# A recommendation tower on one core: the end in batch halves and row tiles, three fill-in matmuls after unit 0's replicas, stores of units 7 to 14 at other places in ScalarE's loop

### What does this kernel compute?

```python
B, F, D = 512, 24, 16                        # samples, tables, embedding width
e = stack([tbl_f[ids[:, f]] for f in range(24)], axis=1)     # [512, 24, 16]
Xk = e
for W in (W0, W1, W2):                       # a cross layer with 64 outputs, three times
    Wr = W.reshape(24, H_prev, 64)           # H_prev = 24, 64, 64
    Xk = einsum('bfd,bhd,fho->bod', e, Xk, Wr)
    outs.append(Xk.sum(axis=2))              # [512, 64]
h = concatenate(outs + [dense_ctx], axis=1)  # [512, 192 + 16]
h = maximum(h @ W_top1 + b_top1, 0)          # 208 -> 512
h = maximum(h @ W_top2 + b_top2, 0)          # 512 -> 256
y = h @ W_top3                               # 256 -> 1
```

### Which lines change?

The first dense layer is computed in two batch halves of 256, which lie in different PSUM banks. Its layer 3 part uses 64 rows of the array for each half, at rows 0 to 63 and 64 to 127, and the dense context has its own matmuls on 32 rows each, issued ahead of the last `outer_sums`. ScalarE empties half 0 and VectorE half 1. The second output block of the second dense layer is computed in halves as well, and the two halves of the last layer are now both written to partition 0. In the last unit, two transposes come after `main2(u, 1)`, and VectorE's sums by sample come after the last product. Three matmuls of 256 columns, into a bank not yet used, follow `replicate(0)`. The stores of units 7, 8 and 9 go to a new place in ScalarE's loop, ahead of `x1_copy(u + 1)`, in iterations 4, 5 and 6; the store of unit 13 goes from the end of iteration 9 to the start of iteration 10, and the one of unit 14 stays at the end of iteration 10. The weights of the first dense layer and the dense context are laid out for this on the host.

```diff
 SWITCH = 7
 WARM = 10
+WARM_2 = 3
 FIRST_STORES = 3
-EARLY_STORES = {0: 3, 1: 4, 3: 6, 4: 7, 7: 10, 8: 11, 9: 12}
-LATE_STORES = {1: 5, 5: 8, 6: 9, 9: 13, 10: 14, 11: 15, 12: 16, 13: 17, 14: 18}
+EARLY_STORES = {0: 3, 1: 4, 3: 6, 7: 10, 8: 11, 9: 12, 10: 13}
+MID_STORES = {4: 7, 5: 8, 6: 9}
+LATE_STORES = {1: 5, 10: 14, 11: 15, 12: 16, 13: 17, 14: 18}
...
+        def h1_bank(q, c):
+
+            return ring[:, 2 * c + q % 2, q // 2 * HALF:(q // 2 + 1) * HALF]
...
@@ -247,10 +257,6 @@
                 layer2(u, 1)
                 if u <= SWITCH:
                     layer1(u + 1)
-                if u == LAST:
-                    dve.wait_ge(s1_done, LAST)
-                    s1_by_sample(0, SMALL)
-                    s1_by_sample(SMALL, LAST)
                 layer2(u, 2)
                 if SWITCH <= u < LAST - 1:
                     layer1(u + 2)
...
@@ -259,27 +265,25 @@
                                      x1_sb[:, u % 2, 0:n // 2 * D].rearrange("p (b d) -> p b d", d=D), AX.X)\
                     .then_inc(s1_done, 1)
 
+            dve.wait_ge(s1_done, UNITS)
+            s1_by_sample(0, SMALL)
+            s1_by_sample(SMALL, UNITS)
             for first, end, units in ((0, BODY, LAST), (BODY, B, UNITS)):
                 dve.wait_ge(g_copied, units)
                 nc.vector.tensor_copy(in_a[H:2 * H, first:end], g_sb[H:2 * H, FH, first:end]).then_inc(in_ready_v, 1)
-                if first == 0:
-                    dve.wait_ge(s1_done, UNITS)
-                    s1_by_sample(LAST, UNITS)
             dve.wait_ge(z3_done, 1)
-            nc.vector.tensor_copy(in_b[0:H, B // 2:B], x2_ps[H:2 * H, 0:B // 2]).then_inc(z3_ready_v, 1)
-            for q in range(1, Q1, 2):
-                dve.wait_ge(h1_done, q + 1)
-                nc.vector.tensor_scalar(h1[:, q], ring[:, q], bt1_sb[:, q:q + 1], 0.0,
+            nc.vector.tensor_copy(in_b[H:2 * H], x2_ps[H:2 * H, 0:HALF]).then_inc(z3_ready_v, 1)
+            dve.wait_ge(w_in, 16 * 9)
+            for k, q in enumerate((0, 2, 1, 3)):
+                dve.wait_ge(h1_done[1], k // 2 + 1)
+                nc.vector.tensor_scalar(h1[:, q, HALF:B], h1_bank(q, 1), bt1_sb[:, q:q + 1], 0.0,
                                         ALU.add, ALU.max).then_inc(h1_ready_v, 1)
-            dve.wait_ge(h2_done, 2)
-            for c in range(2):
-                at = slice(c * B // 2, (c + 1) * B // 2)
-                nc.vector.tensor_scalar(h2[:, 1, at], x2_ps[:, at], bt2_sb[:, 1:2], 0.0, ALU.add, ALU.max)\
-                    .then_inc(h2_ready_v, 1)
-            for c, bank in enumerate((ps6, ps7)):
-                dve.wait_ge(y_done, c + 1)
-                nc.vector.tensor_copy(y_sb[:, c * B // 2:(c + 1) * B // 2], bank[c * H:c * H + 1, 0:B // 2])\
-                    .then_inc(y_ready, 1)
+            for c, bank in enumerate((x2_ps, ps6)):
+                dve.wait_ge(h2_done, c + 2)
+                nc.vector.tensor_scalar(h2[:, 1, c * HALF:(c + 1) * HALF], bank[:, 0:HALF], bt2_sb[:, 1:2], 0.0,
+                                        ALU.add, ALU.max).then_inc(h2_ready_v, 1)
+            dve.wait_ge(y_done[1], 1)
+            nc.vector.tensor_copy(y_sb[:, HALF:B], ring[0:1, 0, 0:HALF]).then_inc(y_ready, 1)
 
         @block.tensor
         def _(pe):
...
+            def mlp_dense():
+                for k in range(2):
+                    for t in range(4):
+                        at = slice(t * 32, (t + 1) * 32)
+                        nc.tensor.matmul(ring[:, t, k * HALF:(k + 1) * HALF], wt1d_sb[at, k], dense_sb[at],
+                                         start=(k == 0), stop=False)
+
+            def mlp_in_a(q, c):
+                nc.tensor.matmul(h1_bank(q, c), wt1a_sb[:, q * 128:(q + 1) * 128],
+                                 in_a[:, c * HALF:(c + 1) * HALF], start=False, stop=False)
...
                                  start=True, stop=True)
             main1(0)
             replicate(0)
+            for k in range(WARM_2):
+                nc.tensor.matmul(ps6[:, 0:256], eye_sb[:], sel_sb[:].rearrange("p j n -> p (j n)"),
+                                 start=True, stop=True)
             pe.wait_ge(w1_in, 16)
             for u in range(UNITS):
                 if u >= 1:
@@ -375,60 +389,60 @@
                 main2(u, 0)
                 if u >= 2:
                     outer_sums(u - 2)
-                if u == LAST:
-                    x2_by_column(u - 1)
-                    x0_by_column(u)
                 main2(u, 1)
                 if u <= SWITCH:
                     main1(u + 1)
+                if u >= 1:
+                    x2_by_column(u - 1)
+                x0_by_column(u)
                 if u < LAST:
-                    if u >= 1:
-                        x2_by_column(u - 1)
-                    x0_by_column(u)
                     replicate(u + 1)
+            main2(LAST, 2)
+
             outer_sums(LAST - 1)
-            main2(LAST, 2)
-
-            pe.wait_ge(w_in, 16 * 8)
+            x2_by_column(LAST)
+            pe.wait_ge(w_in, 16 * 9)
+            mlp_dense()
+            outer_sums(LAST)
             pe.wait_ge(in_ready_v, 1)
-            mlp_in_a(0, 0, BODY)
-            mlp_in_a(1, 0, BODY)
-            x2_by_column(LAST)
-            mlp_in_a(2, 0, BODY)
-            outer_sums(LAST)
-            mlp_in_a(3, 0, BODY)
+            for q in range(Q1):
+                mlp_in_a(q, 0)
 
             pe.wait_ge(g_copied, UNITS)
             for k in range(FH):
                 for c, bank in enumerate((x1_ps, x2_ps)):
-                    mm = nc.tensor.matmul(bank[c * H:(c + 1) * H, 0:B // 2], w2_sb[:, k],
-                                          g_sb[:, k, c * B // 2:(c + 1) * B // 2],
+                    mm = nc.tensor.matmul(bank[c * H:(c + 1) * H, 0:HALF], w2_sb[:, k],
+                                          g_sb[:, k, c * HALF:(c + 1) * HALF],
                                           start=(k == 0), stop=(k == FH - 1))
             mm.then_inc(z3_done, 1)
 
             pe.wait_ge(in_ready_v, 2)
             for q in range(Q1):
-                mlp_in_a(q, BODY, B)
+                mlp_in_a(q, 1)
             pe.wait_ge(z3_ready_a, 1)
             pe.wait_ge(z3_ready_v, 1)
-            for q in range(Q1):
-                nc.tensor.matmul(ring[:, q], wt1b_sb[:, q * 128:(q + 1) * 128], in_b[:], start=False, stop=True)\
-                    .then_inc(h1_done, 1)
-            for m, bank in enumerate((x1_ps, x2_ps)):
+            for q in (0, 2, 1, 3):
+                for c in range(2):
+                    mm = nc.tensor.matmul(h1_bank(q, c), wt1z_sb[c * H:(c + 1) * H, q * 128:(q + 1) * 128],
+                                          in_b[c * H:(c + 1) * H], start=False, stop=(q >= 2))
+                    if q >= 2:
+                        mm.then_inc(h1_done[c], 1)
+            for k, q in enumerate((0, 2, 1, 3)):
+                pe.wait_ge(h1_ready_a, k + 1)
+                pe.wait_ge(h1_ready_v, k + 1)
+                mm = nc.tensor.matmul(x1_ps[:], wt2_sb[:, q, 0:128], h1[:, q], start=(k == 0), stop=(k == Q1 - 1))
+            mm.then_inc(h2_done, 1)
+            for c, bank in enumerate((x2_ps, ps6)):
                 for q in range(Q1):
-                    if m == 0:
-                        pe.wait_ge((h1_ready_a, h1_ready_v)[q % 2], q // 2 + 1)
-                    mm = nc.tensor.matmul(bank[:], wt2_sb[:, q, m * 128:(m + 1) * 128], h1[:, q],
+                    mm = nc.tensor.matmul(bank[:, 0:HALF], wt2_sb[:, q, 128:256], h1[:, q, c * HALF:(c + 1) * HALF],
                                           start=(q == 0), stop=(q == Q1 - 1))
                 mm.then_inc(h2_done, 1)
             pe.wait_ge(h2_ready_a, 1)
-            for c, bank in enumerate((ps6, ps7)):
-                nc.tensor.matmul(bank[c * H:c * H + 1, 0:B // 2], wt3_sb[:, 0:1], h2[:, 0, c * B // 2:(c + 1) * B // 2],
-                                 start=True, stop=False)
-            for c, bank in enumerate((ps6, ps7)):
+            for c, y_ps in enumerate((ps7[0:1, 0:HALF], ring[0:1, 0, 0:HALF])):
+                nc.tensor.matmul(y_ps, wt3_sb[:, 0:1], h2[:, 0, c * HALF:(c + 1) * HALF], start=True, stop=False)
                 pe.wait_ge(h2_ready_v, c + 1)
-                nc.tensor.matmul(bank[c * H:c * H + 1, 0:B // 2], wt3_sb[:, 1:2], h2[:, 1, c * B // 2:(c + 1) * B // 2],
-                                 start=False, stop=True).then_inc(y_done, 1)
+                nc.tensor.matmul(y_ps, wt3_sb[:, 1:2], h2[:, 1, c * HALF:(c + 1) * HALF],
+                                 start=False, stop=True).then_inc(y_done[c], 1)
 
         @block.scalar
         def _(act):
...
@@ -489,6 +503,8 @@
                     x1_copy(u + 1)
                 if u >= 2:
                     g_copy(u - 2)
+                if u in MID_STORES:
+                    store(act, MID_STORES[u])
                 if u <= SWITCH:
                     x1_copy(u + 1)
                 if u >= 1:
@@ -496,20 +512,22 @@
```

(52 more changed lines are left out.)

### What did one profiled run look like?

How to read it: one execution, slowest core, us unless ns; L and a number is a source line. 1 busy time by engine, 2 the same in 40 slices (tenths; PEclk the granted TensorE clock), 3 DMA queues, 4 the chain that set the end, 5 groups by cost and what they waited for, 6 DMA issues and landing times.

```text
span 205.7 us, 4627 instructions
## 1 busy us (share of the span) xinstructions
PE 179.1 (87%) x1867; PEld 122.6 (60%) x1867; DVE 146.2 (71%) x112; ACT 67.0 (33%) x234; POOL 102.5 (50%) x100
## 2 busy tenths in 40 slices
PE   0094997999879896899998999999999998899995
PEld 0083876777656553666666676766766666546541
DVE  1003768688779876999979999999999969600213
ACT  3000044555131442152523525253451633620310
POOL 3777777777878778777787877710000000000000
PEclk9999589999999999999999999999999999999999
DMA  4366775659949499595997769886599100000000
GB/s 108 79 162 165 188 171 134 183 132 250 268 103 271 82 269 264 112 242 113 259 238 168 159 185 245 207 224 194 141 260 280 45 0 2 3 0 3 0 0 0
DMA packets 33688, 30.37 MB, mean 148 GB/s; under 512 B 14754, under 2 KB 23074, under 8 KB 33667
## 3 DMA queue, kind: packets, MB, share of 16 engines
q1 hardware_dynamic: 20258, 28.23, 50.0%
q0 software_dynamic: 3072, 0.79, 4.8%
q10 hardware_dynamic: 10336, 1.05, 4.0%
HBM read 29.01 MB, written 1.05 MB: 146 GB/s over the span
## 4 chain that ended last, share of the span: by engine, by line
PE 59%; DMA 12%; DVE 6%; issue 6%; SPq 5%; POOL 5%; ACT 5%; ACTq 1%; DVEq 0%
PE x_ps L317 29%; PE x_ps L293 7%; DMA ax<-x_rows 5%; POOL emb L195 5%; PE ring L305 5%; DVE z L223 5%; PE ps L351 5%; DMA x_rows<-emb 4%; ACT bd L468 3%; PE x_ps L421 3%; PE x_ps L404 3%; SPq L148 2%; SPq L153 2%; PE ring L358 2%; PE ps L337 2%
## 5 line engine op out<-in xcount | busy, mean ns | idle before, releaser
L223 DVE TENSOR_TENSOR z<-ring,ax 128x2048 f32<-128x2048 f32 (+1 forms) x57 | 108.6, 1948 | 15.2 <-PE ring L305 15.2
L195 POOL DMA_INDIRECT emb<-table,idx_sb x96 | 102.3, 1066 | 31.8 <-issue 29.0
L317 PE MATMUL x_ps<-z,w_sb 128*64 128x256 f32 (+1 forms) x912 | 96.1, 354 | 8.6 <-DVE z L223 5.8
L317 PEld LDWEIGHTS x_ps<-z,w_sb 128*64 128x64 f32 x912 | 61.2, 140 | 33.7 <-ACT x_sb L436 8.6
L209 DVE TENSOR_TENSOR z<-ax,rx 128x1536 f32<-128x1536 f32 (+1 forms) x19 | 28.5, 1498 | 17.3 <-DMA ax<-x_rows 12.5
L468 ACT ACTIVATE bd<-ps,mask_sb 128x96 f32<-128x96 f32 (+1 forms) x152 | 36.8, 425 | 8.3 <-issue 8.1
L436 ACT ACTIVATE x_sb<-x_ps 128x256 f32<-128x256 f32 (+1 forms) x38 | 13.7, 362 | 51.5 <-PE x_ps L293 38.7
L293 PE MATMUL x_ps<-z,w_sb 128*64 128x256 f32 (+1 forms) x228 | 24.9, 355 | 3.8 <-DVE z L209 3.8
L293 PEld LDWEIGHTS x_ps<-z,w_sb 128*64 128x64 f32 x228 | 15.7, 142 | 10.3 <-DVE z L209 5.3
L436 ACT ACTIVATE g_sb<-ps 128x416 f32<-128x416 f32 (+1 forms) x19 | 8.8, 462 | 40.0 <-PE ps L351 35.1
L305 PE MATMUL ring<-x_sb,sel_sb 32*128 32x256 f32 (+1 forms) x304 | 19.5, 370 | 1.1 <-DVE z L223 0.6
(11 more groups left out here) (29 smaller groups left out, 38.7 us busy)
## 6 DMA issues: line engine op xcount, KB each, us to landing
rx<-x_rows SPq DMA_DIRECT2D x39, 256.0 KB
ax<-x_rows SPq DMA_DIRECT2D x39, 256.0 KB
rx<-x_rows SPq DMA_DIRECT2D x18, 128.0 KB
ax<-x_rows SPq DMA_DIRECT2D x18, 128.0 KB
emb<-table,idx_sb POOLq DMA_INDIRECT x96, 3.0
w_sb<-w SPq DMA_DIRECT2D x2, 384.0 KB, 4.8
x_rows<-emb ACTq DMA_DIRECT2D x13, 48.0 KB, 4.9
x0i<-x_rows SPq DMA_DIRECT2D x13, 48.0 KB
```

Source lines behind the costliest of these rows:

```text
L195: nc.gpsimd.indirect_dma_start(out=emb[:, g, :], out_offset=None, in_=table[:, :], in_offset=bass.IndirectOffsetOnAxis(ap=idx_sb[:, g:g + ...
L223: nc.vector.tensor_tensor(z2[:, u % 2, i, 0:J * n * D].rearrange("p (j s n) -> p j s n", j=J, s=2), right[:, :, :, 0:n // 2 * D], left, AL ...
L317: mm = nc.tensor.matmul(x2_ps[s * H:(s + 1) * H, 0:ns], w1_sb[:, i, j], z2[:, u % 2, i, at], start=(i == 0 and j == 0), stop=(i == I - 1 a ...
```

### How fast was the old version?

| what | value |
|---|---|
| time, median of 3 runs | 208.46 us (207.31 to 209.8) |
| the profiled execution's own time | 207.5 us |
| its span in the profile | 205.7 us |
| TensorE matmul busy | 179.1 us (87%) |
| VectorE busy | 146.2 us (71%) |
| ScalarE busy | 67.0 us (33%) |
| GpSimd busy, all of it gathers | 102.5 us (50%) |
| chain that ended last | TensorE 59%, DMA 12%, VectorE 6%, ScalarE 5%, GpSimd 5% |
| granted TensorE clock by fortieths of the span | 9999589999..., then 9 to the end |

### What was predicted before the run?

TensorE was taken to bound the kernel from mid-span to its end, with occasional load waits in the first half. End 1.9, middle 2 and start 0.6 us gave -4.5 us: 204.0 us, range 201.6 to 206.6 us.

### What happened to the run time?

The changed kernel took 206.12 us (median of 20 runs, 202.89 to 208.94) against 208.25 us before (20 runs in the same sessions, 206.17 to 210.97): 2.13 us less. The profiled execution took 205.65 us, its span is 203.8 us.

What follows compares the result with a forecast made beforehand.

Steps and rivals of the forecast that it cites:

- The end: From the last unit's layer 2 to the output: halved layer 3 part, earlier layer 3 and added costs sum to -1.9 us.
- The late in_a part: First dense layer, in_a columns behind layer 3: going from 32 to 256 columns, it was to grow by 0.7 us.
- The stores: Middle, before layer 1 of unit 9: its store leaves up to 2.9 us earlier if gathers are there; counted 2 us.
- The start: Unit 0's layer 2: fill-ins avoid a low clock costing about 2.2 us, much returning to load waits; counted 0.6 us.
- The way to the other side: ScalarE's stores of units 12 to 14 precede their gathers, delaying copies: 3 us lost, start and middle gain nothing, about 209.5 us.

### Why was the prediction right in its direction and range, and where it was too large?

The forecast was 204.0 us, 4.5 us less than before, in a range of 201.6 to 206.6. The kernel took 206.12 us, 2.1 us less and 0.5 us inside the upper end of the range. The main cause of the gain is the rebuilt end, which takes 1.05 us off the chain from the last unit's first layer 2 matmul to the output (31.95 us before, 30.90 after; 30.89 with the end alone), and next to it the new places of the stores: with all stores put back, the rest of the change kept, the kernel took 207.01 us, 0.9 us more by the medians. The three fill-in matmuls gave nothing that can be seen: without them it took 206.23 us. Of the 2.4 us by which the forecast was too large, about 1.1 lie in the stores, 0.85 in the end and 0.5 in the start.

- **The end, forecast 1.9 us, measured 1.05.** The mechanism was right. The layer 3 part on two groups of 64 rows took 1.93 us instead of 3.52, so 1.59 saved (forecast 1.75). The Trainium skill, "TensorEngine Tiling (Array Packing)", section "Theoretical Speedup", gives a speedup of up to 2 times where the small dimension is at most 64. Here it was 3.52 / 1.93 = 1.8 times. Mis-sized were the terms beside it. The late in_a part grew by 0.92 us, not 0.7: four matmuls of 256 columns took 1.93 us, 0.48 each, where the row of the 480-column matmul (1.00 us) already gave 0.53 each. Layer 3 started 0.79 us earlier after the unit's start, not 1.1. The forecast let the dense context's matmuls fit into a wait; they took 1.07 us in the chain. The matmuls behind them began at 180.86 us and the copy that these read had ended at 180.32, so about 0.5 us of them, estimated from these rows, was not hidden. The second dense layer with its halves took 7.09 us instead of 6.88 (3.63 + 1.73 + 1.73), which the sum had left at zero. The last layer with its two halves on one partition cost 0.22 us, forecast 0.25. Together 0.79 - 0.92 + 1.59 - 0.21 - 0.22 = 1.03.
- **The stores, forecast 2 us, measured about 0.9.** The forecast had unit 9's store leave up to 2.9 us earlier, if its gathers were there, and counted 2 us; it took the store's departure for the load's arrival. The store did leave at 63.08 us instead of 65.76. But unit 8's store had moved too, its load began 3.73 us earlier (56.25 against 59.98, right behind that of unit 7) and filled the DMA engines from 58 to 66 us (share 1.06 to 1.08). Unit 9's load, which waits for the store to land, began 1.49 us earlier (68.65 against 70.14), and VectorE's product that needs it 0.62 us earlier. With unit 8's six loads left out it began at 64.78 us and nothing waited for it. With unit 8's gathers left out instead, the store left at 60.33 us, and the load still began only at 67.93. Part of the 0.9 us may be the clock: with the stores put back, six of ten runs had a mean granted clock of 0.983 or 0.984 over the span (206.69 to 209.46 us), against one of 20 runs of the changed kernel. The two profiled executions, both with a low clock from 80 to 84 us, differ by 0.68 us (206.33 and 205.65).
- **The start, forecast 0.6 us, measured 0.1, which is not told from zero.** Unit 1's layer 2 did start 2.32 us earlier, and the forecast was right that most of it would go back into waits for loads. It named the gathers alone as what paces the loads; shown at unit 9 are the full DMA engines, which delay the landing of gathers and store, as the two runs have it in which unit 8's loads or its gathers were left out. In the profiled execution part also went back through the clock: TensorE stood almost still from 78 to 80 us and got 0.60 and 0.55 of its clock in 80 to 84 us, where it had 1.00 before. That unit 9's wait alone swallows the start's gain is not borne out: with that wait gone (unit 8's loads left out), the fill-ins still gained nothing (205.22 us with, 204.03 without, from 6 and 4 runs). Single runs of one kernel spread over some 2 to 6 us, so the forecast's 0.6 is not excluded either.
- **The way to the other side did not come.** It had the stores of units 12 to 14 hold ScalarE until their gathers landed, for a loss of 3 us. The stores of units 12, 13 and 14 left at 91.00, 99.87 and 105.69 us right beside the copies ahead of them. Held were those of units 9, 10 and 11, for 2.66, 1.08 and 3.52 us after the copies ahead (which ended at 60.42, 68.06 and 77.76); the copies behind them, at 64.13, 70.59 and 82.43 us, were released by TensorE, so ScalarE lost nothing on that path. It did come with unit 8's loads left out, where layer 1 of units 9 to 12 came 2.9 to 4.0 us earlier: the stores of units 14 and 15 waited 1.41 and 0.80 us for their gathers, and TensorE behind them stood 1.13 and 0.56 us, so the step itself was sound.

What stays open: how the feed of units 10 to 13 divides between gathers and transfers, and with four to twenty runs that spread over 2 to 6 us, any difference of a few tenths in the times. Open is also how much of the stores' gain is a low clock that comes less often. The 1.05 us of the end rest on the traces: the stretch took 30.89 or 30.90 us in all seven kernels that have the new end, but there is one trace of the end before, and the times of the end alone (0.6 us less, 0.994 to 1.003 as a ratio) do not tell it from zero.

### What carries over to other kernels?

A chain of gather, store and load is moved by its slowest link: an earlier issue of a small store brings little when the transfers of the unit ahead fill the DMA engines at that moment, and moving that unit earlier as well can bring them there; so look at the DMA share where the store will leave, not only at where it leaves now. A lead won early is worth only what is left of it at the last wait for data; follow it from unit to unit in the two traces before counting it. In a tail on the critical path, part of what row tiles save in one group of matmuls can be lost in its neighbours, when the new layout makes them shorter and more numerous: here 1.59 us saved came out as 1.05. Price each of them from a row of the same width.

### What did the runs show of the hardware that was not expected?

A store of 64 KB in all (48 and 16 KB) that left while a load of 1.5 MB filled the DMA engines let the next load begin 5.57 us later in the changed kernel and 7.60 us later when it left at 60.33 us; on nearly idle engines it was 3.60 us. In the kernel before it was 4.38 us (65.76 to 70.14), with unit 8's load begun 5.78 us ahead of the store (6.83 in the changed kernel); what sets this spread stays open. The Trainium skill, "DMA: Bandwidth & Descriptors", section "Queues, rings and completion order", says that each engine takes turns between the queues it has work for, packet by packet. By that a small store is slowed by another queue's loads but not held until they end; the three times fit a shared engine, and no run here shows the turns themselves.

The low clock at the start came and went without the fill-ins. TensorE stood 1.44 us ahead of unit 0's layer 2 in the kernel before, in the changed kernel without fill-ins and in the end alone, and the granted clock from 21 to 26 us was 0.50, 0.66 and 1.00. With the fill-ins it was 1.00 in each profile of a kernel that has them.

Much of the spread between runs of one kernel goes with the clock. In 29 runs of the kernel before that were taken with the experiments, the mean granted clock over the span was 0.991 or 0.992 in 16, which took 206.50 to 208.57 us, and 0.975 to 0.984 in 12, which took 208.83 to 210.84 us.
